# Reordering the last part of a gated attention and mixture-of-experts block

### What does this kernel compute?

```python
x = x + tanh(g_xattn[0]) * _L0_xattn_ref(_layernorm(x), ctx_1024, ctx_1024, Wq, ..., bo)
x = x + tanh(g_ffn[0]) * _L0_ffn_ref(_layernorm(x), ...)

# _L0_ffn_ref, H = 128, D = 256, E = 8, M = 512
sh = _ln(silu(x1) * x2, s_ln_g, s_ln_b)
shared_out = einsum('bth,dh->btd', sh, sw3) + sb3
x_moe = x[index_b, index_t]
shared_scores = sigmoid(x_moe @ sg_w.T + sg_b)
expert_scores = sigmoid(x_moe @ eg_w.T + eg_b)
top1_idx = argmax(expert_scores + exp_bias, axis=-1)
weights = softmax(concatenate([shared_scores, top1_score], -1), -1)
h1 = einsum('md,ehd->meh', x_moe, ew1) + eb1
h2 = einsum('md,ehd->meh', x_moe, ew2) + eb2
z = _ln(silu(h1) * h2, sel_ln_g, sel_ln_b)
out_all = einsum('meh,edh->med', z, ew3) + eb3
final_out = shared_out.at[index_b, index_t].set(shared_out[index_b, index_t] * shared_w + expert_out * expert_w)
```

### What was edited?

It only moves instructions in their engines' programs, except for four keep_busy products fewer (8 + 6 become 10). On TensorE the third batch's down projection goes behind the first expert product. On ACT the gathered norm goes ahead of the eviction of the third transpose (z_evac(2)), which goes behind the evictions of the gathered rows; the scores' sigmoid goes ahead of the last shared norm; the output shares go behind the last expert gate. On DVE the statistics in attention go behind the copies of kvd, a remainder (rows_lo) ahead of a residual add, another residual add behind the routing, and masked tiles between the halves of the selections. On POOL the four gathers of output rows, which stood in a row, go one by one between scales and masks, and the last base rows behind masks.

```diff
@@ -625,9 +625,7 @@
             up_again(3)
             ffn_down(1, 2)
             z_t(2)
-            keep_busy(8)
-            ffn_down(2, 6)
-            keep_busy(6)
+            keep_busy(10)
 
             pe.wait_ge(xgn_ready, 1)
             for k in range(KD):
@@ -691,6 +689,7 @@
             pe.wait_ge(xgT_ready, KD)
             pe.wait_ge(ew_lo, EC)
             expert_up(0, 0)
+            ffn_down(2, 6)
             pe.wait_ge(gate_added, 1)
             pe.wait_ge(oh3_ready, 1)
             bank5_bf = bank[5][:].bitcast(BF16)
@@ -918,16 +917,16 @@
             gate_sigmoid(3, 0)
             z_norm(2)
             gate_sigmoid(3, 1)
-            z_evac(2)
             gathered_norm()
             for k in range(KD):
                 act.wait_ge(pe_xgt, k + 1)
                 act.activation(full[:, k, :], bank[k][:], ACT.Copy).then_inc(xg_full, 1)
             for k in range(KD):
                 act.activation(xgT2[0][:, k, :], bank[k][:], ACT.Copy).then_inc(xgT_hi, 1)
-            z_norm(NB - 1)
+            z_evac(2)
             act.wait_ge(gate_added, 1)
             act.activation(sc[:], lg[:], ACT.Sigmoid).then_inc(sc_ready, 1)
+            z_norm(NB - 1)
             act.wait_ge(pe_oht, 1)
             act.activation(ohT[:], bank[5][:].bitcast(BF16)[0:3 * E, 0:MT * P].rearrange("p (t q) -> p t q", t=MT),
                            ACT.Copy).then_inc(ohT_ready, 1)
@@ -1001,10 +1000,10 @@
             expert_norm(1)
             expert_z(1)
             expert_gate(2)
+            expert_norm(2)
+            expert_z(2)
+            expert_gate(3)
             output_share()
-            expert_norm(2)
-            expert_gate(3)
-            expert_z(2)
             expert_norm(3)
             expert_z(3)
 
@@ -1207,9 +1206,6 @@
                 if first:
                     dve.wait_ge(in_x, 16)
                     x_stats(2)
-                else:
-                    x1_stats(b - 1)
-                if first:
                     dve.wait_ge(kvd_zero, 2)
                 dve.wait_ge(pe_kvt, b + 1)
                 src = bank[0][:, 0:2 * P].rearrange("p (q n d) -> p n q d", q=PAIRS, n=2)
@@ -1222,8 +1218,10 @@
                 for a in range(2):
                     half = slice(64 * a, 64 * a + 64)
                     dve.tensor_copy(dst[half, :, HD * a:HD * a + HD], src[half, 0, :, :]).then_inc(kvd_ready, 1)
-                if b == 0:
+                if first:
                     x_stats(3)
+                else:
+                    x1_stats(b - 1)
 
             for b in range(NB):
                 attention(b, b == 0)
@@ -1273,8 +1271,8 @@
             swiglu_stats(1)
             swiglu(2)
             swiglu_stats(2)
+            rows_lo(NB + 3)
             shared_out(0, 2)
-            rows_lo(NB + 3)
 
             step[0] = 0
             dve.wait_ge(xg_in, 16 * MT)
@@ -1287,7 +1285,6 @@
             swiglu(3)
             swiglu_stats(NB - 1)
             shared_out(1, 2)
-            shared_out(2, 6)
             for k in range(KD):
                 dve.wait_ge(xg_full, k + 1)
                 dve.wait_ge(xgT_hi, k + 1)
@@ -1337,6 +1334,7 @@
                     dve.wait_ge(h_step, 2 * EP * t + 2 * EP)
                     dve.sem_inc(hs_ready, 1)
 
+            shared_out(2, 6)
             step[0] = 0
 
             def expert_swiglu(t):
@@ -1379,11 +1377,13 @@
             shared_out(NB - 1, 6)
             select_hidden(1, (2, 3))
             expert_swiglu(1)
+            select_hidden(2, (0, 1))
             expert_masked(0)
-            select_hidden(2, (0, 1, 2, 3))
+            select_hidden(2, (2, 3))
             expert_swiglu(2)
+            select_hidden(3, (0, 1))
             expert_masked(1)
-            select_hidden(3, (0, 1, 2, 3))
+            select_hidden(3, (2, 3))
             expert_swiglu(3)
             combine(0)
             expert_masked(2)
@@ -1548,8 +1548,8 @@
             pool.tensor_tensor(rsg[:], veg[:], neg_half[:, 0:MT], ALU.pow).then_inc(g_step, 1)
             pool.wait_ge(g_step, 3)
             pool.tensor_tensor(nrg[:], nmg[:], rsg[:], ALU.mult).then_inc(rsg_ready, 1)
+            rs3_pow(3)
             z_low(2)
-            rs3_pow(3)
             z_low(3)
 
 
@@ -1604,22 +1604,24 @@
             z_expert_low(0)
             masked_low(0)
             expert_scale(1)
+            for n in range(2):
+                pool.wait_ge(out_stored[n], 32)
+            gather_out(0)
             z_expert_low(1)
             masked_low(1)
-            for n in range(2):
-                pool.wait_ge(out_stored[n], 32)
-            for t in range(MT):
-                gather_out(t)
+            gather_out(1)
             expert_scale(2)
+            gather_out(2)
             z_expert_low(2)
+            gather_out(3)
+            expert_scale(3)
+            masked_low(2)
             base_rows(0)
-            expert_scale(3)
+            z_expert_low(3)
             base_rows(1)
-            masked_low(2)
+            masked_low(3)
             scatter(0)
             base_rows(2)
-            z_expert_low(3)
-            masked_low(3)
             base_rows(3)
             scatter(1)
             scatter(2)
```

### Where does the old version spend its time?

One profiled execution on the slowest core, in us unless ns is written; L12 is line 12 of the kernel. 1 busy time (PEld: TensorE's weight loads), 2 busy tenths in 40 slices (PEclk: granted clock), 3 DMA queues, 4 the chain that ended last, 5 costly groups with the idle time before them and its releaser, 6 DMA issues.

```text
span 209.4 us, 5243 instructions
## 1 busy us (share of the span) xinstructions
PE 182.5 (87%) x2056; PEld 140.1 (67%) x2056; DVE 129.9 (62%) x350; ACT 105.8 (51%) x211; POOL 120.4 (57%) x156
## 2 busy tenths in 40 slices
PE   7879899989999999999978999678999999349580
PEld 5767657777677867788656988667766678237460
DVE  5768685796637574375844886783645778823500
ACT  4538693356924577264945478464465453050100
POOL 1023888978998399900673968734010245718961
PEclk9999999999999999999999999999799999958967
DMA  5999400270057000803000021503200200300010
GB/s 157 312 362 370 161 27 3 61 294 3 2 178 273 0 0 0 250 0 101 4 0 3 0 100 41 162 0 133 68 3 0 78 24 0 99 2 0 28 52 25
DMA packets 12113, 17.68 MB, mean 84 GB/s; under 512 B 1192, under 2 KB 9512, under 8 KB 12096
## 3 DMA queue, kind: packets, MB, share of 16 engines
q1 hardware_dynamic: 11200, 15.77, 22.8%
q0 software_dynamic: 608, 1.58, 2.4%
q10 hardware_dynamic: 288, 0.12, 0.2%
HBM read 11.17 MB, written 4.72 MB: 76 GB/s over the span
## 4 chain that ended last, share of the span: by engine, by line
PE 61%; DVE 16%; ACT 6%; issue 5%; DMA 5%; POOL 5%; SPq 1%; DVEq 0%; POOLq 0%; ACTq 0%
PE bank L368 14%; PE bank L369 12%; PE bank L370 12%; PE bank L445 4%; PE bank L450 3%; PE bank L425 3%; DMA xs<-in_x 3%; PE bank L434 2%; DVE st L1022 2%; DVE xnT_lo L1016 2%; PE bank L417 2%; PE bank L382 2%; DVE ctx_lo L1016 2%; POOL qf L1600 1%; DMA qf<-out,gidx 1%
## 5 line engine op out<-in xcount | busy, mean ns | idle before, releaser
L784 ACT ACTIVATE kf<-bank 128x512 f32<-128x512 f32 x24 | 12.6, 601 | 9.2 <-PE bank L417 9.2
L790 ACT ACTIVATE qf<-bank,cols_sb 128x512 f32<-128x512 f32 x24 | 14.7, 686 | 5.0 <-PE bank L425 5.0
L1438 POOL TENSOR_TENSOR ews_lo<-ew_st,ews_hi 128x512 fp32r<-128x512 f32 x12 | 15.1, 1286 | 1.3 <-ACT ews_hi L801 0.8
L1334 DVE SCALAR_TENSOR_TENSOR at<-bank,oh,at 128x256 f32<-128x256 f32 x28 | 13.6, 484 | 3.0 <-PE bank L370 1.4
L1424 POOL TENSOR_SCALAR xn<-xs,nm_cur,rs_cur 128x256 f32<-128x256 f32 x8 | 5.3, 678 | 15.4 <-PE bank L382 15.4
L368 PE MATMUL bank<-ews_hi,kT_hi 128*128 128x512 f32 x32 | 14.2, 442 | 0.0
L1512 POOL TENSOR_TENSOR ctx_lo<-kTf,ctx_hi 128x512 fp32r<-128x512 f32 x4 | 5.2, 1293 | 14.8 <-ACT ctx_hi L895 14.6
L370 PE MATMUL bank<-ews_lo,kT_hi 128*128 128x512 f32 x32 | 13.1, 411 | 0.0
L369 PE MATMUL bank<-ews_hi,kT_lo 128*128 128x512 f32 x32 | 13.1, 410 | 0.0
L773 ACT ACTIVATE ctx_hi<-at 128x512 fp32r<-128x512 f32 x8 | 4.6, 624 | 15.0 <-DVE at L1148 15.0
L562 PE MATMUL bank<-bias,ones 128*128 128x256 bf16 x32 | 9.0, 282 | 3.6 <-POOL ctx_lo L1512 2.0
(11 more groups left out here) (244 smaller groups left out, 611.6 us busy)
## 6 DMA issues: line engine op xcount, KB each, us to landing
ew_st<-in_ew SPq DMA_DIRECT2D x4, 768.0 KB, 4.7
scratch_x<-xs SPq DMA_DIRECT2D x4, 512.0 KB, 4.3
out<-kf SPq DMA_DIRECT2D x4, 512.0 KB, 3.0
ctx_sb<-in_ctx_t SPq DMA_DIRECT2D x3, 512.0 KB, 6.3
xs<-in_x SPq DMA_DIRECT2D x1, 1536.0 KB, 12.3
x_cur<-xs SPq DMA_DIRECT2D x3, 512.0 KB, 6.6
ctx_sb<-in_ctx_t SPq DMA_DIRECT2D x2, 256.0 KB, 4.6
xs<-in_x SPq DMA_DIRECT2D x1, 512.0 KB, 6.7
```

The costliest lines, as they stand in the source:

```text
L784: act.activation(kf_flat[:, j * 512:j * 512 + 512], bank[2 + g][:], ACT.Relu).then_inc(kf_act, 1)
L790: act.activation(qf[:, j, :], bank[2 + g][:], ACT.Relu, bias=col(C_BF)).then_inc(qf_act, 1)
L1334: last = dve.scalar_tensor_tensor(acc, halves(bank[j])[:, r, :], oh[:, t, u:u + 1], addend, ALU.mult, ALU.add)
L1438: pool.tensor_tensor(ew2[1][:, b * ECB + n, :], ew_st[:, n, :], ew2[0][:, b * ECB + n, :].bitcast(F32), ALU.subtract).then_inc(ew_lo, 1)
```

### What were the times without the change?

| | before |
|---|---|
| time, median of 3 | 210.35 us |
| the profiled execution's own time | 211.27 us |
| its span in the profile | 209.4 us |
| mean granted TensorE clock | 0.961 |
| PE busy | 182.5 us (87%) |
| DVE busy | 129.9 us (62%) |
| POOL busy | 120.4 us (57%) |
| ACT busy | 105.8 us (51%) |

### What was expected?

No single engine but two ACT waits were taken to bound the changed part: gathered norm behind an eviction, output share awaiting the last gather. Front 2.5 plus end 6.0 us gave 8.5, from 210.35 to about 202; predicted 202.2 us, range 199.5 to 206.5.

### What happened to the run time?

The edit saved 4.0% of the run time.

The changed kernel takes 202.4 us (median of 4, 200.5 to 203.22) against 210.55 us (median of 4) before. The ratio is 0.9596, 95% interval 0.9543 to 0.9648, which is 8.5 us less (7.4 to 9.6). Ratios leave out an execution that is over 1.5% above the fastest of its kernel, medians keep it.

What follows compares the result with a forecast made beforehand.

Steps and rivals of the forecast that it cites:

- The end gains 6.0 us.: Kernel's end: last down product ends near 197.6 instead of 203.6; last scatter, at 205.43 before, moves by 6 us.
- With one gather in each gap, the third norm no longer waits for rows.: End, POOL and ACT: gathers spread, so first down product starts right after last up product, near 180 instead of 186.5.
- The front gains 2.5 us.: Front, net: the second expert product, at 151.76 before, comes 2.5 us earlier.
- 2.4 + 2.0: Front: gathered norm about 2.4 us earlier; TensorE without projection and fillers between norm and transposes, about 2.0 us more.
- The projection's 1.9 us come back.: Front, TensorE: the third down projection's 1.9 us return as a cost behind the first expert product.
- With the eviction behind it the gathered norm starts about 2.4 us earlier.: Front, ACT: norm's scale is ready at 138.2 but it starts at 140.74, behind the third transpose's eviction; gains about 2.4 us.
- The remainder's earlier place on DVE is absorbed by the gather, and the early copies in attention gain nothing.: DVE: no gain from either; the gather's arrival sets the scale, and the last queries' relu on ACT ends after the copies.
- Sum: 8.5 us.: Whole kernel: front 2.5 plus end 6.0 us, from 210.35 to about 202 us.
- TensorE could fall to the lower clock ahead of the experts and stay there.: Strongest counter-case, before expert products: 50 slow products at 0.20 us each cost 10 us, giving 212 us; slower overall 0.04.

Runs made afterwards that it cites:

- the end's changes alone: Kernel before plus spread output gathers, base rows behind masks on POOL, output shares behind last gate on ACT, masked tiles between selection halves on DVE: 204.91 us, ratio 0.9703.
- the front alone: Kernel before with all edits except the end's: gathered norm, third down projection, fewer fillers, remainder and residual adds, attention statistics: 205.94 us, ratio 0.9765.

### Why was the prediction right, and where a term was mis-sized?

The main cause of the 8.5 us: the end of the kernel lost a wait that two orders made together. Four gathers issued in a row held POOL for 4.9 us with the third block's scale behind them, and ACT's output share (the scaling of the gathered output rows) waited for the last of them to land with the third norm behind it. TensorE stood for 6.2 us and then ran its next eight down products at the lower clock, 0.43 us apart instead of 0.23. With the end's changes alone the kernel took 204.91 us, 6.3 less than the 211.2 us beside it, and the time from the last selection to the last scatter fell from 22.6 to 16.9 us. The rest is the front, where the gathered norm starts right behind its scale.

Times of the front are counted from attention's start, a short step on DVE that came at 27.89 us before and at 27.06 after with nothing changed ahead of it; so this offset of 0.8 us is out.

- "The end gains 6.0 us." Right: the time from the last selection to the last scatter fell by 5.8 us, from 22.6 to 16.9, in the changed kernel and with the end's changes alone. The steps to it held as well. With the end's changes alone the first down product started at 180.9 (forecast 180; before, in the same view, 186.2), the fourth norm at 187.15 (forecast 186.3), the combine behind the last down product at 198.2 (forecast 197.6 for that product's end).
- "With one gather in each gap, the third norm no longer waits for rows." Half of the cause. It is the share's move that frees the norm from the rows: that move alone took 2.5 us off (1.1 to 3.9). Spreading the gathers frees the norm's scale; with the share late, putting the row back cost 3.2 to 4.7 us. With the share early the row could not be spread in this way, by the kernel's order (this was not run): the fourth gather stands behind the third block's low part, which needs the third norm, and the share, which awaits all four gathers, would stand ahead of that norm.
- "The front gains 2.5 us." Near, and right on average rather than in each term. Where the clock fell near the first expert products in both orders, the last selection ended 2.0 to 2.9 us earlier, and where it fell in neither, 3.3 to 3.4. The pair of traces alone shows 4.1; 0.8 to 2.1 us of that go with the granted clock, which fell in some executions of either order. The gathered norm started 2.7 us earlier (2.4 forecast), and TensorE's transposes followed it 2.1 us behind instead of 4.1, as forecast. The first expert product came 4.4 us earlier, which is the forecast's 2.4 + 2.0.
- "The projection's 1.9 us come back." This is the term that was mis-sized. Without a fall of the clock, the second expert product followed the first by 2.7 us in the old order and by 3.9 in the new, so only 1.2 us came back. TensorE had stood for 0.75 us there, waiting for a step of DVE, and the projection fills that wait. The second product was then 3.2 us earlier, not 2.5. With a fall, as in the trace that the forecast was read from, TensorE had no wait there, and the gap grew by 2.1 us.
- "With the eviction behind it the gathered norm starts about 2.4 us earlier." It did, by 2.7, but the eviction's place gives only 1.6 of them. With the eviction put first again the kernel took 203.47 us against 202.4, with overlapping intervals.
- "The remainder's earlier place on DVE is absorbed by the gather, and the early copies in attention gain nothing." Right for this kernel. The statistics of the gathered rows started 0.2 us earlier. With the eviction put first again, though, the eviction and the norm behind it still came 1.1 us earlier than in the kernel before, so in that order the remainder's place may count; it was not run alone. The last denominators' products began at 105.04 instead of 105.84, uncorrected, and that 0.8 is the same offset, though the copies ended at 103.2 instead of 105.4. What they awaited was ACT's last relu, which ended at 105.74 before.
- "Sum: 8.5 us." Right at 8.5 (7.4 to 9.6), and that it fits to a tenth is luck: the clock alone moves the front's part by 0.8 us and more. The parts measured alone are more than the whole: 6.3 and 5.3 us. In its trace the front alone also shortened the unchanged end from 22.6 to 20.7 us: the last block's down products ran at the full clock there, and mostly at the lower one before. Whether the front brought that is open, as they ran at the full clock too with the share alone moved. The end's own changes take that part anyway: from 20.7 they go to 16.9, which is 3.8 us, and 5.3 + 3.8 is 9.1.
- "TensorE could fall to the lower clock ahead of the experts and stay there." It did not stay. With the front's changes alone the granted clock was 0.57 in one stretch of 4 us and 1.00 in the next; before it was 0.59 and then 0.99; in the changed kernel's trace it did not fall there at all.

The products of 512 columns stood 0.43 us apart at the lower level of TensorE's clock and 0.23 at the full one, in the kernel before and in the others. The Trainium skill, "TensorE: Matmul & The Clock Gate", section "Wait — 56ns, not 53.3ns?", states 426.7 ns and 215.7 ns for back-to-back matmuls of 512 columns; the trace agrees at the lower level and is some 8% above it at the full one.

In the kernel before, the share's wait for the gathered rows ended at 183.87, 2.86 us after the last gather's issue began at 181.01. A gather carries 128 rows of 1 KB. The Trainium skill, "DMA: Bandwidth & Descriptors", section "Anatomy of one DMA — SWDGE (gpsimd) path", gives a fit of 2.0 us + bytes / 436e3, by which an estimate is 2.3 us; the trace has 2.86, and it decides. By that fit the landing would be mostly a fixed delay; no run here varies the size of a gather.

### What carries over to other kernels?

Where one engine issues a row of gathers and another awaits the last of them, ask what small step stands behind each: here a scale of 1.2 us behind the row, and a norm of 0.5 us behind the wait, held the whole pipeline. Move the consumer behind all work that does not need the rows, and then break up the row: the first alone brought 2.5 us of the end's 6.3. When parts are measured alone, do not add them: 6.3 and 5.3 us were 8.5 together here, most likely as slow products that one part saves can't be saved again.

A product moved into a place costs its length less the wait that stood there: 1.9 us of products cost 1.2. Whether there is a wait can depend on the clock of the trace that is read, so look at more than one.

### What did the hardware show that was not expected?

The granted clock of the same program differs from execution to execution. The changed kernel's four runs had a mean of 0.986, 0.986, 0.969 and 0.978 at 200.5, 202.09, 203.22 and 202.71 us. Near the first expert products a stretch of 4 us had 0.57 or 0.59 in some traces, and 1.00 throughout in others with the same order of TensorE's products up to there. Traces with the fall reached the end of the last selection 0.7 to 2.1 us later than traces of the same order without it. One pair of traces would have given that to the change.

An indirect gather of 128 rows keeps POOL for 0.95 to 1.1 us, with 0.3 us to the next: four in a row make 4.9 us (177.10 to 181.96 before) in which a scale of three small steps can't run.
